# Score units of equal size in the softplus attention of a two-layer language model

**Profiler page.** One profiled execution on the slowest core, in us unless ns is written; L12 is line 12 of the kernel. 1 busy time (PEld: TensorE's weight loads), 2 busy tenths in 40 slices (PEclk: granted clock), 3 DMA queues, 4 the chain that ended last, 5 costly groups with the idle time before them and its releaser, 6 DMA issues. The chain is left out here.

```text
span 1264.6 us, 17955 instructions
## 1 busy us (share of the span) xinstructions
PE 989.1 (78%) x5745; PEld 526.9 (42%) x5745; DVE 822.9 (65%) x1513; ACT 649.8 (51%) x868; POOL 492.7 (39%) x403
## 2 busy tenths in 40 slices
PE   4867576777677777767999908779888988887999
PEld 4756112222222221553555506533343343336788
DVE  5372699999999999464455465377676666707422
ACT  1533588888888888222222204215544555563642
POOL 5246877787777777103555414620000000001200
PEclk9978667776776676867999959859999999999999
DMA  7027730330330000061222143852133330000001
GB/s 262 30 70 180 98 52 2 51 51 1 50 50 0 0 1 1 15 254 49 73 72 73 53 141 110 170 72 32 23 49 53 52 47 7 2 1 2 9 26 34
DMA packets 46746, 73.12 MB, mean 58 GB/s; under 512 B 8208, under 2 KB 28944, under 8 KB 46416
## 3 DMA queue, kind: packets, MB, share of 16 engines
q1 hardware_dynamic: 41648, 57.71, 22.1%
q0 software_dynamic: 5024, 14.42, 3.7%
HBM read 49.99 MB, written 21.89 MB: 57 GB/s over the span
## 5 line engine op out<-in xcount | busy, mean ns | idle before, releaser
L520 PE MATMUL ps<-stacks 96*128 96x512 bf16 (+7 forms) x768 | 240.0, 387 | 114.6 <-DVE soft_probs L692 96.6
L707 POOL TENSOR_TENSOR soft_probs<-soft_probs 128x1024 f32<-128x1024 f32 (+2 forms) x160 | 274.5, 1722 | 91.9 <-DVE soft_probs L692 91.8
L1343 DVE TENSOR_REDUCE mx<-ps 128x1 f32<-128x512 f32 (+3 forms) x384 | 186.1, 548 | 69.6 <-PE ps L1280 56.1
L1326 ACT ACTIVATE probs<-ps 128x1024 f32<-128x1024 f32 (+2 forms) x160 | 147.4, 937 | 152.6 <-PE ps L524 88.6
L520 PEld LDWEIGHTS ps<-stacks 96*128 96x128 bf16 (+1 forms) x768 | 74.5, 107 | 291.9 <-DVE soft_probs L692 188.3
L682 DVE TENSOR_SCALAR soft<-ps 128x1024 f32<-128x1024 f32 (+2 forms) x160 | 177.0, 1107 | 20.0 <-PE ps L524 16.2
L692 DVE TENSOR_TENSOR soft_probs<-ps,soft 128x1024 f32<-128x1024 f32 (+2 forms) x160 | 177.8, 1111 | 17.1 <-ACT soft L671 16.9
L669 ACT ACTIVATE soft<-soft 128x1024 f32<-128x1024 f32 (+2 forms) x160 | 154.7, 967 | 51.6 <-DVE soft L682 48.7
L671 ACT ACTIVATE soft<-soft 128x1024 f32<-128x1024 f32 (+2 forms) x160 | 155.4, 972 | 5.1
L1277 PE MATMUL ps<-stacks 96*128 96x512 bf16 (+3 forms) x384 | 112.9, 353 | 21.0 <-DVE mx L1343 18.1
L544 PE MATMUL ps<-soft_probs,vg 128*32 128x512 f32 (+3 forms) x768 | 120.3, 711 | 9.8 <-POOL soft_probs L707 5.1
(11 more groups left out here) (199 smaller groups left out, 1469.2 us busy)
## 6 DMA issues: line engine op xcount, KB each, us to landing
stacks<-qk_parts SPq DMA_DIRECT2D x192, 128.0 KB, 5.9
qk_parts<-splits SPq DMA_DIRECT2D x32, 384.0 KB, 2.5
ew<-in_expert_w SPq DMA_DIRECT2D x8, 768.0 KB, 8.5
ffn_xT<-y_rows SPq DMA_DIRECT2D x16, 256.0 KB, 4.6
raw_w<-in_w SPq DMA_DIRECT2D x2, 1024.0 KB, 7.4
x_rows<-ffn_xn SPq DMA_DIRECT2D x2, 1024.0 KB, 5.6
out<-h SPq DMA_DIRECT2D x16, 128.0 KB, 1.7
wqkv_sb<-in_wqkv SPq DMA_DIRECT2D x2, 768.0 KB, 13.9
```

What stands on the lines that cost most here:

```text
L520: last = nc.tensor.matmul(ps[:, first_bank + bank, col:col + cols], stack[0:rows_, 1, j, i * P:(i + 1) * P], stack[0:rows_, 0, j, q0:q0 + ...
L707: nc.gpsimd.tensor_tensor(pr, pr, pr, ALU.mult).then_inc(sq_done, 1)
L1326: nc.scalar.activation(filled(probs[:, s % NP], s), filled(ps[:, 2 * (s % 2):2 * (s % 2) + 2, :], s), ACT.Exp).then_inc(p_done, 1)
L1343: nc.vector.reduce_max(dst, ps[:, MAX_BANKS[w % 3], 0:keys], AX.X).then_inc(am_done, 1)
```

**Timings so far.**

| what | value |
|---|---|
| median of three executions | 1266.4 us |
| the profiled execution's own time | 1266.37 us |
| its span | 1264.6 us |
| mean granted TensorE clock | 0.846 of full speed |
| busy, whole span: TensorE, VectorE, ScalarE, GpSimd | 78%, 65%, 51%, 39% |
| softplus stage, first cap to last maximum | 135.7 to about 506 us |
| from 320 to 370 us, busy: TensorE, VectorE, ScalarE, GpSimd | 35.23, 46.69, 42.15, 37.84 us of 50 |
| granted TensorE clock in that stretch | 0.73 |
| VectorE cap of 1024, 768, 512 columns | 1214, 946, 680 ns |
| ScalarE exponential of 1024, 768, 512 columns | 1053, 839, 621 ns |
| GpSimd square of 1024, 768, 512 columns | 1892, 1466, 1039 ns |
| VectorE's division of the sums, three operations | 164, 253 and 424 ns |

**Computes.**

```python
scores = jnp.einsum('bhqd,bhkd->bhqk', q, k) * hs ** (-0.5)
p = jax.nn.softplus(scores)
p = p * p
p = p * causal
attn = p / (jnp.sum(p, axis=-1, keepdims=True) + 1e-09)
out = jnp.einsum('bhqk,bhkd->bhqd', attn, v)
```

**Change tried.** The packing of strips into units becomes an object, and each attention stage has its own. The softmax stage keeps the twenty units of before. In the softplus stage the strip of 128 queries no longer makes a unit of its own: its heads 0 and 1 lie in the last 128 columns of the two banks of the first unit of the 384 strip of the same query chunk, and heads 2 and 3 in the second. All eighteen units have 1024 columns. The strips' values are multiplied in the order in which their last unit comes, and the ring of square buffers in SBUF has nine places and not ten. Other lines of the diff only pass the object on.

```diff
--- before.py
+++ after.py
@@ -45,10 +45,50 @@
     NC_ = T // 512
     NS = len(STRIPS)
 
-    UNITS = [(m, heads) for m in range(NS) for heads in (((0, 1, 2, 3),) if STRIPS[m][2] <= 256 else ((0, 1), (2, 3)))]
-    NU = len(UNITS)
-    OF_STRIP = [[u for u in range(NU) if UNITS[u][0] == m] for m in range(NS)]
-    LAST = {qc: max(m for m, s in enumerate(STRIPS) if s[0] == qc) for qc in range(QC)}
+    class Units:
+
+
+        def __init__(self, of_strip):
+            self.units = [unit for m in range(NS) for unit in of_strip(m)]
+            self.n = len(self.units)
+            self.last_unit = [max(u for u in range(self.n) if any(x == m for x, _ in self.units[u])) for m in range(NS)]
+
+            self.strips = sorted(range(NS), key=lambda m: (self.last_unit[m], m))
+            self.rank = [self.strips.index(m) for m in range(NS)]
+            self.last = {qc: [m for m in self.strips if STRIPS[m][0] == qc][-1] for qc in range(QC)}
+
+        def of_head(self, m, j):
+            return [u for u in range(self.n) if any(x == m and j in heads for x, heads in self.units[u])][0]
+
+        def place(self, u, m, j):
+
+            heads = [h_ for x, h_ in self.units[u] if x == m][0]
+            cols = STRIPS[m][2]
+            if len(heads) == 4:
+                return j * cols // 512, j * cols % 512
+            return heads.index(j), 512 - cols if len(self.units[u]) > 1 and cols == P else 0
+
+        def filled(self, buf, u):
+
+            (m, heads), cols = self.units[u][0], STRIPS[self.units[u][0][0]][2]
+            if len(heads) == 4:
+                return buf[:, 0:4 * cols // 512, :]
+            return buf[:, 0:2, 0:cols if len(self.units[u]) == 1 else 512]
+
+        def used(self, u):
+            return max(self.rank[m] for m, _ in self.units[u]) + 1
+
+    def one_strip(m):
+        return [((m, heads),) for heads in (((0, 1, 2, 3),) if STRIPS[m][2] <= 256 else ((0, 1), (2, 3)))]
+
+    def shared(m):
+        qc, _, cols = STRIPS[m]
+        if cols == 256:
+            return [((m, (0, 1, 2, 3)),)]
+        if cols == P:
+            return []
+        also = [x for x in range(NS) if STRIPS[x][0] == qc and STRIPS[x][2] == P] if cols == 384 else []
+        return [tuple((x, heads) for x in [m] + also) for heads in ((0, 1), (2, 3))]
 
...
+        def pe_scores(units, first_bank, u, stack, rows_):
+            for m, heads in units.units[u]:
+                qc, i, cols = STRIPS[m]
+                diag = i >= 4 * qc
+                q0 = qc * 512 + 512 - cols
+                for j in heads:
+                    bank, col = units.place(u, m, j)
+                    last = nc.tensor.matmul(ps[:, first_bank + bank, col:col + cols],
+                                            stack[0:rows_, 1, j, i * P:(i + 1) * P],
+                                            stack[0:rows_, 0, j, q0:q0 + cols], start=True, stop=not diag)
+                    if diag:
+                        last = nc.tensor.matmul(ps[:, first_bank + bank, col:col + P], identb[:], mask_kq[:],
+                                                start=False, stop=True)
+            return last
...
+        def ready_strip(units, u):
+
+            return [m for m in units.strips if u == units.last_unit[m]]
+
+        def pe_values(pe, units, n, m, bank, vg, prob):
+
+
             qc, i, cols = STRIPS[m]
-            diag = i >= 4 * qc
-            q0 = qc * 512 + 512 - cols
-            for j in heads:
-                bank, col = place(u, j)
-                last = nc.tensor.matmul(ps[:, first_bank + bank, col:col + cols],
-                                        stack[0:rows_, 1, j, i * P:(i + 1) * P], stack[0:rows_, 0, j, q0:q0 + cols],
-                                        start=True, stop=not diag)
-                if diag:
-                    last = nc.tensor.matmul(ps[:, first_bank + bank, col:col + P], identb[:], mask_kq[:],
-                                            start=False, stop=True)
-            return last
-
-        def ready_strip(u):
-
-            return [m for m in range(NS) if u == OF_STRIP[m][-1]]
-
-        def pe_values(pe, n, m, bank, vg, prob):
-
-
-            qc, i, cols = STRIPS[m]
-            if m == 0:
+            if m == units.strips[0]:
...
-                u = [u for u in OF_STRIP[m] if j in UNITS[u][1]][0]
-                half, col = place(u, j)
+                u = units.of_head(m, j)
+                half, col = units.place(u, m, j)
                 last = nc.tensor.matmul(ps[32 * j:32 * j + 32, bank, 512 - cols:512], vg[:, i, j, :],
-                                        prob(u)[:, half, col:col + cols], start=(i == 0), stop=(m == LAST[qc]))
+                                        prob(u)[:, half, col:col + cols], start=(i == 0), stop=(m == units.last[qc]))
...
+        def turn(units, step, lag, after):
+
+            return [qc for qc in range(QC) if step == units.last_unit[units.last[qc]] + lag + after]
...
+        def values_used(units, n, u, size):
 
 
             if u >= size:
-                return NS * n + UNITS[u - size][0] + 1
-            return 0 if isinstance(n, int) and n == 0 else NS * (n - 1) + UNITS[u - size + NU][0] + 1
-
-        def over_groups(eng, per, tail, step):
+                return NS * n + units.used(u - size)
+            return 0 if isinstance(n, int) and n == 0 else NS * (n - 1) + units.used(u - size + units.n)
...
-            LAG, NP = 5, 10
+            units = Units(shared)
+            NU = units.n
+            LAG, NP = 5, 9
             TAIL = NP + 1
             assert NU % NP == 0
             with ExitStack() as scope:
...
+            units = Units(one_strip)
+            NU = units.n
             LAG, NP = 8, 10
             MAX_BANKS = (4, 5, 7)
             TAIL = NP + 1
-            assert NU % NP == 0
+            assert NU % NP == 0 and NU % 2 == 0
```

More of the change, by code:

```diff
@@ L541, in pe_values, with act_sums @@
             for j in range(4):
-                u = [u for u in OF_STRIP[m] if j in UNITS[u][1]][0]
-                half, col = place(u, j)
+                u = units.of_head(m, j)
+                half, col = units.place(u, m, j)
                 last = nc.tensor.matmul(ps[32 * j:32 * j + 32, bank, 512 - cols:512], vg[:, i, j, :],
-                                        prob(u)[:, half, col:col + cols], start=(i == 0), stop=(m == LAST[qc]))
+                                        prob(u)[:, half, col:col + cols], start=(i == 0), stop=(m == units.last[qc]))
             last.then_inc(pv_done, 1)
-        def act_sums(act, n, qc, bank, oT):
-            act.wait_ge(pv_done, 1 + NS * n + LAST[qc] + 1)
+        def act_sums(act, units, n, qc, bank, oT):
+            act.wait_ge(pv_done, 1 + NS * n + units.rank[units.last[qc]] + 1)
             act.wait_ge(o_ps, 1 + QC * n + qc)
@@ L573, in dve_norm, with over_groups @@
                 ALU.mult).then_inc(attn_done, 1)
-        def turn(step, lag, after):
-            return [qc for qc in range(QC) if step == OF_STRIP[LAST[qc]][-1] + lag + after]
+        def turn(units, step, lag, after):
+            return [qc for qc in range(QC) if step == units.last_unit[units.last[qc]] + lag + after]
         def reach(n):
             return 1 + (max(n, 0) if isinstance(n, int) else n)
-        def values_used(n, u, size):
+        def values_used(units, n, u, size):
             if u >= size:
-                return NS * n + UNITS[u - size][0] + 1
-            return 0 if isinstance(n, int) and n == 0 else NS * (n - 1) + UNITS[u - size + NU][0] + 1
-        def over_groups(eng, per, tail, step):
+                return NS * n + units.used(u - size)
+            return 0 if isinstance(n, int) and n == 0 else NS * (n - 1) + units.used(u - size + units.n)
+        def over_groups(eng, units, per, tail, step):
             def rest(it, rnd, i, last):
-                for s in range(tail, NU):
+                for s in range(tail, units.n):
                     step(it, rnd, i, s)
@@ L598, in rest @@
                         step(it + 1, rnd + (i + 1) // per, (i + 1) % per, s)
-                    step(it, rnd, i, NU + s)
+                    step(it, rnd, i, units.n + s)
             for s in range(tail):
@@ L632, in sc @@
                 def sc(i, u):
-                    return filled(ps[:, 2 * ring(i, u):2 * ring(i, u) + 2, :], u)
+                    return units.filled(ps[:, 2 * ring(i, u):2 * ring(i, u) + 2, :], u)
                 @block.sync
@@ L650, in step @@
                             pe.wait_ge(mx_done, reach(NU * it + s - 2))
-                            pe_scores(2 * ring(i, s), s, stacks[:, i], KR).then_inc(sc_ps, 1)
+                            pe_scores(units, 2 * ring(i, s), s, stacks[:, i], KR).then_inc(sc_ps, 1)
                         v = s - LAG
-                        for m in ready_strip(v):
+                        for m in ready_strip(units, v):
                             pe.wait_ge(sq_done, 1 + NU * it + v + 1)
```

(56 more changed lines are left out.)

**After the run.** The kernel now needs 0.78% less time.

The kernel after took 1258.28 us (median of 15 executions, 1252.68 to 1260.8) against 1267.46 us before (15 executions, 1260.71 to 1273.99). The ratio is 0.9922, with a 95% interval of 0.9903 to 0.9941: 8 to 12 us faster. The profiled execution's span went from 1264.6 to 1256.4 us.

The account below looks back on a forecast made before the run. VectorE was taken to set the softplus stage's pace; 0.7 us a group from the unit loop and 0.6 from size changes were put together as 1.2, 10 us in all, giving 1257 us, between 1248 and 1265.

Parts of the forecast that it names:

- The fixed cost of the passes: Softplus stage: two passes of each kind dropped per group, 0.06 us fixed per pass; 0.24 us a group, 2 us in all.
- The term for the unit loop: Softplus stage: cap, exponential, logarithm, maximum as a loop over two units; eighteen take 42.0 us, twenty 42.7; 0.7 us a group.
- The term for the neighbours: Softplus stage, where sizes change: short VectorE pass waits beside long ScalarE pass; third to half of 16.9 us, 0.6 us a group.
- The loss on TensorE: Shared units' four pairs of score matmuls: TensorE 0.6 us late at four units a group, 19 us lost, kernel 1276 us.
- Fewer passes: Rival stated with the experiments: fewer passes won the time; without logarithm, kernel after stays 8 to 10 us ahead; no chance given.
- The ring of nine square buffers: Rival stated with the experiments: fixed buffer ring won the time; without logarithm, lead stays 8 to 10 us; no chance given.
- TensorE's granted clock: Rival stated with the experiments: higher TensorE clock won the time; without logarithm, lead stays 8 to 10 us; no chance given.

**Why the prediction was right, and where its terms were wrong.**

**The main cause.** The kernel after is 9.2 us faster (1267.46 to 1258.28 us) because units of one size let VectorE, which sets the pace of the softplus stage, wait less for ScalarE: 1.7 us after, 14.2 us before. The maximum of a unit can start when its exponential and logarithm are done, and meanwhile VectorE has its own cap, the maximum before and the next cap to do. For 1024 columns among equals these fill 3.4 us against a chain of 3.53 us; next to a unit of 512 columns they fill 2.9 us, and VectorE stands for 0.5 us. With the logarithm left out of the kernel before, these waits were zero, and the units beside small ones fell from 2.35 to 2.84 us to VectorE's own 1.73 to 2.26 us. How much of the lead this wait alone makes was not isolated, since unevenness costs waits for TensorE too (see the rivals).

**The direction and the total were right, partly by luck.** I forecast 1257 us, 10 us of gain, within 1% as the likeliest, and no change in the softmax stage. Measured were 9.2 us, a ratio of 0.9922. The stage gave 10.1 us, and what lies outside it took 1.9 us more. But the sum did not follow from its own figures. The loop of 2.33 us a unit against 1.85 and 1.37 for small ones gives 0.8 us a group and not 0.7, and a third to a half of 16.9 us is 0.7 to 1.1 us a group and not 0.6. Added up rightly they give 12 to 15 us. That the number came so close is the sum of too small an entry for the gain and none for the loss.

**The fixed cost of the passes was right.** I put two dropped passes of each kind at 0.24 us a group, 2 us in all. VectorE's bound, the sum of its passes' distances from start to start, fell from 41.07 to 40.79 us a group, 0.28 us, 2.2 us in all. Passes that follow each other overlap: a distance of 1.13 us against 0.60 us for half the columns leaves only some 0.07 us fixed. The Trainium skill, "VectorE: DVE Perf Modes", section "The TRN2 errata", gives an fp32 tensor_tensor (N + 151)/0.96 ns, 1224 ns for 1024 columns; the trace agrees with 1219 ns. If those 151 cycles, 157 ns, were saved whole with each dropped pass, the 32 dropped VectorE passes would have brought 5.0 us, as an estimate from the page; the distances measured here decide for 2.2.

**The term for the unit loop was mis-sized and misplaced.** I took each unit's own chain of cap, exponential, logarithm and maximum as a loop over two units, 1.85 us for 768 and 1.37 us for 512 columns, and counted 0.7 us a group for it. Small units did not run at such a pace: they took 1.46, 1.73 or 2.00 us where neighbours let them, which is VectorE's bound. The loss sat in their neighbours.

**The term for the neighbours was too small.** I gave a third to a half of VectorE's waits for the logarithm to places where sizes change, and entered 0.6 us a group. Nearly all went: 12.5 of 14.2 us, 1.6 us a group. One wait of 0.2 us a group stayed, where ScalarE copies the sums.

**The loss on TensorE was left out of the sum.** I named it only as the way to the other side: TensorE 0.6 us late at each of four units a group, 19 us in all. It came at two units of eighteen, both just behind the transposes of the sums, and only one of them a shared unit, with up to 1.06 us. VectorE's waits for TensorE grew from 5.2 to 9.0 us. Its caps of the other three shared units did not wait for TensorE at all, so in this trace the four pairs of score matmuls that I feared were not late by themselves. With transposes and division one step later, these waits fell to 0.4 us and the kernel took 1252.06 us, 0.9853 of before: 6 to 9 us of the change's worth had been given back there. In the waits as listed, 12.5 us won from ScalarE and 2.2 from shorter bounds make 14.7, less 3.8 for TensorE are 10.9, against 10.1 in the stage.

**Rivals.** Fewer passes account for 2.2 us and not for the rest: with the twenty units of before in another order the kernel was 10 us slower in one order and 6 us slower in another, at the same passes and columns. The ring of nine square buffers and not ten held nothing up: in neither trace is a maximum listed as waiting for TensorE to free one. TensorE's granted clock was 0.71 of full speed in the stage before and 0.78 after (150 to 490 us). It does not set the time alone, since the slower of those two orders had 0.75, more than the kernel before. It has a part in the waits for TensorE, though: in the kernel after, eight value matmuls and four transposes took 1.93 and 1.12 us at a granted clock of 0.50, ahead of a wait of 1.06 us, and 1.06 and 0.66 us at 1.00, ahead of none.

Unevenness acts on TensorE as well: without the logarithm neither kernel had a listed wait for ScalarE, and equal units still led, 1246.21 to 1252.02 us, since VectorE ran ahead of TensorE in a row of small units (9.6 us of waits against 4.6). In the stage 7.9 of the 10.1 us of lead were left. So equal sizes are what wins, as the orders of units show too, but how the win divides between ScalarE's chain, TensorE's lateness and the higher clock was not separated.

**What to carry to other kernels.**

Where a ring of units passes through several engines, price a small unit by the time it takes away from its neighbours' chains, not by its own chain or its fixed cost: compare what the pacing engine does between handing a unit on and taking it back with the other engines' chain. When units are merged, look at what else stands in the other engines' order just ahead of the larger unit, and put periodic work (here transposes) into a step that has none. The Trainium skill, "Perfetto Trace Analysis", section "Identifying Performance Opportunities", says to look for the gaps of the limiting engine and for what releases them; here its gaps, sorted by releaser before and after, gave both the gain and what was given back.

**What was not expected of the hardware.**

The granted TensorE clock over the same stretch of the stage (150 to 490 us) rose with equal units although the products were the same: 0.71 before and 0.78 after, 0.70 and 0.77 without the logarithm. With the transposes later it stayed at 0.71 and 0.78; with the small units together it was 0.69, and with them apart 0.75. The stretches in question, before and after; columns are the window, busy time of TensorE, its weight loads, VectorE, ScalarE and GpSimd (instructions), the clock, the DMA share and GB/s:

```profile
150.00:490.00 340.00, 245.02 (x1360) 73.74 (x1354) 318.31 (x337) 288.45 (x310) 255.80 (x153) 0.71 0.20 27
```

```profile
150.00:490.00 340.00, 228.16 (x1396) 77.92 (x1388) 325.93 (x319) 292.81 (x289) 261.01 (x143) 0.78 0.19 27
```

TensorE did slightly more (1396 against 1360 matmuls) in less busy time. The clock between the two levels is an average over 1.2 and 2.4 GHz: in the kernel after, a score matmul of 512 columns took 0.63 us at 308.5 us, where the granted clock was 0.50, and 0.39 us at 312.8 us, where it was 1.00. Why the even flow was granted more was not tried.
